# A graph adjacency builder whose loop takes one destination tile a pass instead of two, with its setup moved between engines

## The chip, the cores and the metric

The kernel runs on one core of a Trainium2 chip. The core has five engines that run their own instruction streams: TensorE (PE; its weight loads are shown as PEld), VectorE (DVE), ScalarE (ACT), GpSimd (POOL) and SyncE (SP), which here only issues DMAs. The engines meet at semaphores. The metric is the time of one execution on the device in microseconds (us), lower is better.

## The reference, cut to what matters

Input are 3125 nodes with 256 features and 50000 edges, sorted by destination; the density of edges falls with the number of the node (`dst` is a squared uniform number), so the first nodes have many edges and the last few. Three graph convolutions follow, then a mixture of eight experts:

```python
row = concat(src, arange(N)); col = concat(dst, arange(N))      # edges and a self loop for each node
deg = segment_sum(ones, row)
norm = rsqrt(deg)[row] * rsqrt(deg)[col]
conv(h, W, b) = segment_sum((h @ W)[col] * norm, row) + b       # three times, relu behind each
x = x + conv3(...) @ Wfc + bfc
x = x + experts(layernorm(x))                                   # eight experts, capacity 489, routed by argmax
```

## The kernel before, in words

The kernel turns the edge list into a dense matrix of edge counts, `AT` (3125 x 3125 in f16, 25 tiles of 128 destinations), in the function `adjacency`. The convolutions (`convolutions`) are then matmuls with that matrix, and the experts (`experts`) follow. The change touches `adjacency` alone.

`adjacency` has a setup and a loop.

**Setup.** SP loads the edges. DVE computes for every edge a key (destination times 8 plus the eighth of the sources it falls in) and a low part (the source within that eighth), lines 338 to 343. The matrix is cut into 200 windows of 16 destinations; a window covers 128 keys and 391 low values. DVE finds the first and the last edge tile (128 sorted edges) that touches each window (lines 347 to 359), POOL reduces this over the partitions (line 316), and DVE writes the number of passes and the first edge tile of every window to `ranges` (lines 366 to 371). PE transposes the low parts and the keys (line 481), so that an edge lies on a partition and an edge tile is a column. DVE copies these out of PSUM to `low_of` and `key_of` (lines 361 and 363). POOL writes the constants: an identity (lines 291 to 296), several small ramps (`iota`, lines 297 to 311), and `iota_keys` (line 313), a ramp over 1024 with each value repeated four times, 4096 values a partition. They count up the semaphore `consts_set`, and the others wait for a number of it: a number, not an item, so the order of writing matters.

**Loop.** For a destination tile `d` (128 destinations, 8 windows `q`), ACT has written `near_keys` (line 453): the keys of all edge tiles, less the tile's base, four neighbours side by side; there are two of these, for even and odd tiles (`b`). For each window DVE makes one-hot matrices: one `narrow` (line 385) for the keys of four edge tiles, three `wide` (line 381) for the low parts. PE multiplies them and adds up in PSUM (line 494), ACT copies the window out (line 469), SP sends it to its place in `AT` by DMA (line 284), POOL adds the diagonal (line 323), and PE adds up degrees two tiles behind (line 504). Where a window has more than three edge tiles, an inner loop under an `If` makes four more a time (lines 406 to 417). At the last window of a tile DVE also takes the layer norm statistics of 128 rows of `x` (line 394) and loads the 16 numbers of the next tile's windows from `ranges` into registers (line 390).

On DVE the loop runs over pairs of tiles: the body has the code of an even tile and of an odd tile one after the other, since `b` (which of the two `near_keys`, which of the two sets of registers) is fixed in the code. It takes 12 passes; the 25th tile has its own copy of the code behind the loop. So DVE branches back 11 times. ACT, SP and POOL are written out; PE loops over single tiles.

DVE may be four windows ahead of PE (`RING` is 4; it waits on `win_ready`, line 401), ACT eight ahead of the DMAs (`rows_landed`). DVE starts the loop behind `ranges_set` 4 and `consts_set` 11, PE behind `ranges_set` 4.

Of the kernel before, what the change touches and what calls it, by code (L numbers as in the profile page):

```python
# [23 lines left out]
F16 = mybir.dt.float16  # L24
I32 = mybir.dt.int32
U32 = mybir.dt.uint32
ALU = mybir.AluOpType
# [155 lines left out]
def adjacency(nc, io, t, E, EFULL, EREST):  # L183

    with ExitStack() as ctx:
# [20 lines left out]
        iota_keys = area(WPT * P * KEYS // 2).bitcast(F16).rearrange("p (c g) -> p c g", g=KEYS)  # L206
        near_keys = area(2 * XT * KEYS // 2).bitcast(F16).rearrange("p (b t g) -> p b t g", b=2, g=KEYS)
        iota_row = area(200).bitcast(F16)
        low_of, key_of = area(ET), area(ET)
        stage = area(STAGE * 200).bitcast(F16).rearrange("p (r c) -> p r c", r=STAGE)  # L210
# [24 lines left out]
        ranges = sb("ranges", [P, NW + WPT, 2], I32)  # L235
        key_base = sb("key_base", [P, NT], F32)
        one16 = sb("one16", [P, 2], F16)
        zero16 = sb("zero16", [P, 32], F16)
# [14 lines left out]
        keys_set, turned, reach_set, ranges_set = sem("keys_set"), sem("turned"), sem("reach_set"), sem("ranges_set")  # L253
        keys_near, hots_ready = sem("keys_near"), sem("hots_ready")
        more_ready = [sem(f"more_ready_{g}") for g in range(MORE)]
        more_free = [sem(f"more_free_{half}") for half in range(2)]
# [31 lines left out]
        def _(pool):  # L288
            pool.memset(dst_i[:, 3 * P:4 * P], NOWHERE).then_inc(edges_blank, 1)
            pool.memset(src_i[:, 3 * P:4 * P], NOWHERE).then_inc(edges_blank, 1)  # L290
            pool.memset(ident[:, :], 0.0).then_inc(pool_step, 1)
            pool.wait_ge(pool_step, 1)
            pool.affine_select(out=ident[:, :], in_=ident[:, :], compare_op=ALU.not_equal, fill=1.0, base=0,
                               pattern=[[-1, P]], channel_multiplier=1).then_inc(pool_step, 1)
            pool.wait_ge(pool_step, 2)
            pool.tensor_copy(ident16[:, :], ident[:, :]).then_inc(consts_set, 1)
            pool.iota(win_lo, [[P, NW]], base=0, channel_multiplier=0,
# [7 lines left out]
                      allow_small_or_imprecise_dtypes=True).then_inc(consts_set, 1)  # L305
            pool.iota(iota_row, [[1, 400]], base=0, channel_multiplier=0,
                      allow_small_or_imprecise_dtypes=True).then_inc(consts_set, 1)
            pool.memset(ranges[:, NW:NW + WPT, :], 1).then_inc(consts_set, 1)
            pool.memset(one16[:, :], 1.0).then_inc(consts_set, 1)
            pool.memset(zero16[:, :], 0.0).then_inc(consts_set, 1)  # L310
            pool.iota(key_base[:, :], [[-WPT * P, NT]], base=0, channel_multiplier=0,
                      allow_small_or_imprecise_dtypes=True).then_inc(consts_set, 1)
            pool.iota(iota_keys, [[1, WPT * P], [0, KEYS]], base=0, channel_multiplier=0,
                      allow_small_or_imprecise_dtypes=True).then_inc(consts_set, 1)
            pool.wait_ge(reach_set, 1)
            pool.partition_all_reduce(reach_all, reach_1, P, RMAX).then_inc(reach_set, 1)
            pool.wait_ge(ranges_set, 4)
            pool.memset(AT[:, :, SQ * SC:NP], 0.0).then_inc(consts_set, 1)
# [8 lines left out]
        def _(dve):  # L327
# [20 lines left out]
            then(dve.tensor_reduce(kmax, keys, AX.X, ALU.max))  # L348
            dve.wait_ge(consts_set, 9)
            for b in range(ETB):  # L350
# [8 lines left out]
            dve.tensor_reduce(reach_1, reach, AX.X, ALU.max).then_inc(reach_set, 1)  # L359
            dve.wait_ge(turned, 1)  # L360
            dve.tensor_copy(low_of, prep_ps[:, 0, :]).then_inc(ranges_set, 1)
            dve.wait_ge(turned, 2)
            dve.tensor_copy(key_of, prep_ps[:, 1, :]).then_inc(ranges_set, 1)
            dve.wait_ge(reach_set, 2)
# [5 lines left out]
                              ALU.logical_shift_right).then_inc(ranges_set, 1)  # L370
            dve.tensor_scalar(ranges[:, 0:NW, 1], lo_f, float(XT - KEYS), None, ALU.min).then_inc(ranges_set, 1)
            dve.wait_ge(ranges_set, 4)
            dve.wait_ge(consts_set, 11)
            more = dve.alloc_register("dve_more")
            tile = dve.alloc_register("dve_edge_tile")
            range_regs = [[dve.alloc_register(f"dve_range_{b}_{n}") for n in range(2 * WPT)] for b in range(2)]
            dve.reg_mov(more, 0)
# [4 lines left out]

            def narrow(hots, b, q, t, count):

                return dve.tensor_tensor(hots, iota_keys[:, q * P:(q + 1) * P, 0:count],  # L385
                                         near_keys[:, b, bass.ds(t, 1), 0:count].to_broadcast([P, P, count]),
                                         ALU.is_equal)

            def load_ranges(d, b):
                dve.load(range_regs[b], ranges[0:1, bass.ds(d * WPT, WPT), :].rearrange("p w r -> p (w r)"))  # L390

# [3 lines left out]

            def block(d, b, q):
                n = dve.snap(range_regs[b][2 * q], min_val=1, max_val=XT // MORE + 1)
                first = dve.snap(range_regs[b][2 * q + 1], min_val=0, max_val=XT - KEYS)
                if q == 0:
                    dve.wait_ge(keys_near, d + 1)  # L400
                dve.wait_ge(win_ready, d * WPT + (q + 1))
                narrow(dst_hots[:, q % RING, :, :], b, q, first, KEYS)
                for g in range(GT):
                    last = wide(src_hots[:, q % RING, g, :], first + g)
                last.then_inc(hots_ready, 1)
                with dve.If(n > 1):
                    dve.reg_add(tile, range_regs[b][2 * q + 1], GT)
                    with dve.Fori(1, n):
                        c = dve.snap(more, min_val=0, max_val=NW * (XT // MORE + 1))
                        at = dve.snap(tile, min_val=GT, max_val=XT - MORE)  # L410
                        for half in range(2):
                            dve.wait_ge(more_free[half], c + 1)
                            narrow(dst_more[:, half, :, :], b, q, at + 2 * half, MORE // 2)
                            for g in (2 * half, 2 * half + 1):
                                wide(src_more[:, g, :], at + g).then_inc(more_ready[g], 1)
                        dve.reg_add(tile, tile, MORE)
                        dve.reg_add(more, more, 1)

            def destinations(d, b, last):
                for q in range(WPT):  # L420
                    if q == WPT - 1:
                        statistics(d)
                        if not last:
                            load_ranges(d + 1, 1 - b)
                    block(d, b, q)

            load_ranges(0, 0)
            with dve.Fori(0, NT // 2) as pair:
                for b in range(2):
                    destinations(pair * 2 + b, b, False)  # L430
            destinations(NT - 1, 0, True)
            dve.wait_ge(stats_set, NT)
# [16 lines left out]
        @block.scalar  # L449
        def _(act):  # L450
            def bring_keys_near(d):

                act.activation(near_keys[:, d % 2, :, :],
                               bass.AP(key_of.tensor, key_of.offset, [key_of.ap[0], [1, XT], [1, KEYS]]),
                               ACT.Identity, bias=key_base[:, d:d + 1]).then_inc(keys_near, 1)

            act.wait_ge(consts_set, 10)
            act.wait_ge(ranges_set, 2)
            bring_keys_near(0)
            bring_keys_near(1)  # L460
            for w in range(NW):
                d = w // WPT
                if w % WPT == 2 and 1 <= d < NT - 1:
                    act.wait_ge(hots_ready, d * WPT + 1)
                    bring_keys_near(d + 1)
                act.wait_ge(win_ready, RING + w + 1)
                if w >= STAGE:
                    act.wait_ge(rows_landed[w % STAGE], 16 * (w // STAGE))
                act.activation(stage[:, w % STAGE, 0:SC], win_ps[:, w % WBUF, 0:SC], ACT.Copy).then_inc(win_out, 1)  # L469
            act.wait_ge(roots_set, 1)  # L470
            act.activation(vroot[:, :], var[:, :], ACT.Sqrt).then_inc(roots_set, 1)
            act.wait_ge(roots_set, 3)
            act.activation(root[:, :], deg[:, :], ACT.Sqrt).then_inc(roots_set, 1)

        @block.tensor
        def _(pe):
# [7 lines left out]
            pe.matmul(deg_ps[:, 0:NT], ident16[:, :], zero16[:, 0:NT], start=True, stop=False, skip_group_check=True)  # L484
            pe.wait_ge(ranges_set, 4)
            pe.sem_inc(win_ready, RING)
# [1120 lines left out]
```

## Time and profile before

| what | us |
|---|---|
| median of 3 runs | 1596.85 (1595.46 to 1598.28) |
| the profiled execution, time | 1596.38 |
| its span, first to last instruction | 1594.5 |
| mean granted TensorE clock | 0.929 |
| setup of `adjacency`, to the loop's first instruction on DVE | 34.25 |
| `adjacency`, to the last normalising factor on DVE | 404.6 |

The span is what lies between the first and the last instruction of the program; the 1.88 us beside it lie outside and stay as they are. All times of rows are counted from the start of the span. The profile names an instruction by its engine and line; register, branch and semaphore instructions are not shown, so time that DVE spends on them or waiting for code shows as idle time before its next instruction, in brackets with what the profile takes for the releaser. "issue" there means that it waited for nothing that the profile shows.

### The profile page before, as it was taken

The numbers are of one execution on the slowest core, as the hardware profiler recorded it, in microseconds if no ns is written. First come the engines' busy times: TensorE is split into PE (matmuls) and PEld (weight loads), VectorE is DVE, ScalarE is ACT, GpSimd is POOL, SyncE is SP. The second block draws the span as 40 slices with busy tenths as digits, with TensorE's granted clock in tenths as the row PEclk, the third lists the DMA queues.
The fourth block names the chain that finished last, engine by engine and source line by source line (L and its number), as shares of the span: only waits on it lengthen the run. The fifth ranks groups of instructions, "written<-read, shape, count | busy, mean of one in ns | idle before, by whom it ended". The sixth has DMA issues, their size and how long they took to land. (4 is left out here: it accounts for less than half of the span.)

```text
span 1594.5 us, 25000 instructions
## 1 busy us (share of the span) xinstructions
PE 1380.8 (87%) x7750; PEld 884.3 (55%) x7751; DVE 709.5 (44%) x1978; ACT 405.9 (25%) x684; POOL 206.3 (13%) x233
## 2 busy tenths in 40 slices
PE   1767556566899999999999999999997998699996
PEld 0233333333455575555556865555555887589896
DVE  7988667687510261101002430110102777477674
ACT  1123343344100250101002420110102333064452
POOL 3000000000000120000002400000003332324341
PEclk9987786777899999999999999999998999599998
DMA  0112343444302362201114631210216542134441
GB/s 14 28 45 57 74 84 72 74 77 83 87 16 74 98 196 83 81 0 41 47 63 122 176 112 41 82 41 0 84 50 205 156 125 99 56 121 157 142 150 40
DMA packets 131635, 133.63 MB, mean 84 GB/s; under 512 B 11782, under 2 KB 123490, under 8 KB 130347
## 3 DMA queue, kind: packets, MB, share of 16 engines
q1 hardware_dynamic: 127403, 123.65, 27.6%
q0 software_dynamic: 4096, 8.56, 1.7%
q14 instruction: 98, 0.80, 0.2%
q8 instruction: 38, 0.62, 0.2%
HBM read 69.05 MB, written 46.57 MB: 73 GB/s over the span
## 5 line engine op out<-in xcount | busy, mean ns | idle before, releaser
L1096 PE MATMUL banks<-AT,work 128*128 (+2 forms) x2254 | 430.5, 352 | 0.0
L494 PE MATMUL win_ps<-work 128*128 128x391 f16 x776 | 223.1, 416 | 147.5 <-DVE work L381 135.3
L1096 PEld LDWEIGHTS banks<-AT,work 128*128 (+1 forms) x2254 | 219.2, 97 | 210.1
L804 DVE TENSOR_SCALAR work<-banks,scale 128x446 f32<-128x446 f32 x30 | 20.5, 682 | 478.3 <-PE banks L1102 356.3
L381 DVE TENSOR_SCALAR work<-work 128x391 f16<-128x391 f16 x776 | 207.0, 321 | 0.1
L1113 PE MATMUL banks<-AT,work 128*128 128x446 f16 (+1 forms) x1050 | 199.0, 352 | 0.0
L494 PEld LDWEIGHTS win_ps<-work 128*128 128x128 f16 x776 | 74.0, 119 | 220.4 <-DVE work L381 163.6
L925 ACT ACTIVATE work<-banks,scale 128x447 f32<-128x447 f32 (+1 forms) x40 | 25.3, 632 | 523.5 <-PE banks L1102 371.7
L469 ACT ACTIVATE work<-win_ps 128x391 f16<-128x391 f32 x200 | 96.1, 498 | 234.2 <-PE win_ps L494 232.7
L1113 PEld LDWEIGHTS banks<-AT,work 128*128 128x128 f16 x1050 | 102.1, 97 | 96.4
L774 POOL TENSOR_TENSOR agg_lo<-work,agg_hi 128x512 fp32r<-128x512 f32 (+3 forms) x75 | 80.9, 1080 | 537.6 <-ACT agg_hi L942 530.3
L385 DVE TENSOR_TENSOR work<-work 128x512 f16<-128x512 f16 (+1 forms) x288 | 109.5, 380 | 80.7 <-issue 50.0
L1135 PE MATMUL banks<-w_hi,agg_hi 128*128 128x512 f32 (+1 forms) x250 | 101.8, 407 | 10.3 <-POOL agg_lo L774 10.3
L1135 PE MATMUL banks<-w_lo,agg_hi 128*128 128x512 f32 (+1 forms) x250 | 98.5, 394 | 0.0
L1135 PE MATMUL banks<-w_hi,agg_lo 128*128 128x512 f32 (+1 forms) x250 | 98.5, 394 | 0.0
L870 DVE SCALAR_TENSOR_TENSOR work<-banks,dinv,work 128x512 f32<-128x512 f32 (+1 forms) x75 | 56.2, 749 | 85.6 <-PE banks L1135 84.9
L504 PEld LDWEIGHTS deg_ps<-one,AT 128*128 (+1 forms) x625 | 56.9, 112 | 44.9 <-issue 30.7
L1563 PE MATMUL expert_banks<-xst_parts,w_hi 128*128 128x490 f32 x256 | 79.6, 393 | 1.4 <-issue 1.4
L1581 PE MATMUL expert_banks<-w_hi,hid_hi 128*128 128x256 f32 (+1 forms) x256 | 72.8, 285 | 0.0
L1581 PE MATMUL expert_banks<-w_lo,hid_hi 128*128 128x256 f32 (+1 forms) x256 | 72.0, 281 | 0.0
L1581 PE MATMUL expert_banks<-w_hi,hid_lo 128*128 128x256 f32 (+1 forms) x256 | 71.8, 281 | 0.0
L1506 ACT ACTIVATE AT<-expert_banks,AT 128x489 f32<-128x489 f32 x64 | 42.9, 670 | 85.2 <-PE expert_banks L1563 85.2
(209 smaller groups left out, 1622.5 us busy)
## 6 DMA issues: line engine op xcount, KB each, us to landing
AT<-work SPq DMA_DIRECT2D x200, 97.8 KB, 3.3
AT<-in_L_ffn_w SPq DMA_DIRECT2D x16, 1024.0 KB, 5.9
h_dram<-work SPq DMA_DIRECT2D x48, 256.0 KB, 2.6
work<-agg_dram SPq DMA_DIRECT2D x24, 512.0 KB, 4.1
agg_dram<-work SPq DMA_DIRECT2D x40, 223.0 KB, 2.7
work<-h_dram SPq DMA_DIRECT2D x8, 1088.0 KB
agg_dram<-work SPq DMA_DIRECT2D x30, 223.5 KB, 2.9
rows_dram<-AT SPq DMA_DIRECT2D x24, 256.0 KB
```

The source lines that it names most:

```text
L381: return dve.tensor_scalar(hots[:, 0:SC], iota_row[:, 0:SC], low_of[:, bass.ds(t, 1)], None, ALU.is_equal)
L385: return dve.tensor_tensor(hots, iota_keys[:, q * P:(q + 1) * P, 0:count], near_keys[:, b, bass.ds(t, 1), 0:count].to_broadcast([P, P, cou ...
L469: act.activation(stage[:, w % STAGE, 0:SC], win_ps[:, w % WBUF, 0:SC], ACT.Copy).then_inc(win_out, 1)
L494: return pe.matmul(win_ps[:, q % WBUF, 0:SC], dst_hot, src_hot[:, 0:SC], start=first, stop=last, skip_group_check=True)
L504: mm = pe.matmul(deg_ps[:, s:s + 1], row[:, s * P:(s + 1) * P], one16[:, 0:1], start=False, stop=False, skip_group_check=True)
L774: pool.tensor_tensor(lo[:, 0:k, 0:m], agg_in[tile // LT % 3][:, 0:k, a:a + m], hi[:, 0:k, 0:m].bitcast(F32), ALU.subtract).then_inc(agg_lo ...
L870: dve.scalar_tensor_tensor(out=y_ring[0:m, at % 2, :], in0=banks[0:m, tile % 2, :], scalar=dinv[0:m, tile:tile + 1], in1=bias[0:m, :], op0 ...
L1096: pe.matmul(banks[:, c, 0:CS[c + 1] - CS[c]], parts[n % 2][:, part, bass.ds(d, 1), :].rearrange("p a f -> p (a f)"), AT[:, bass.ds(d, 1), ...
L1113: mm = pe.matmul(banks[:, c, 0:CS[c + 1] - CS[c]], parts[n % 2][:, part, d, :], AT[:, d, CS[c]:CS[c + 1]], start=(d == 0 and part == 0), s ...
L1135: mm = pe.matmul(banks[0:m, tile % 2, :], a[:, kk, 0:m], b[:, kk, :], start=(kk == 0 and b is w_hi and a is hi), stop=(kk == k - 1 and a i ...
L1563: mm = pe.matmul(banks[:, 2 + g % 3, 0:CE], a[:, k, m * P:(m + 1) * P], b[:, k, :], start=(k == 0 and a is w1_hi and b is xst_hi), stop=(k ...
L1581: mm = pe.matmul(banks[0:m, 5 + s % 2, 0:D], a[:, k, s * P:s * P + m], b[:, k, :], start=(k == 0 and a is hid_hi and b is w2_hi), stop=(k ...
```

## The change

- **The loop on DVE** takes one tile a pass, 25 passes, with no separate code for the last. The two `near_keys` lie in one table, the even tiles' first, the odd ones' behind it (400 edge tiles each), and `low_of` is written twice to match. The first edge tile in `ranges` is therefore given an offset of 400 for odd tiles: a new small table `side` (written by POOL) is added in the last instruction of the setup, now a `scalar_tensor_tensor`. There is one set of registers; the last window's two numbers are moved to registers of their own before the next tile's are loaded.
- **`iota_keys`** is no longer written by POOL. POOL's plain ramp `iota_row` grows from 400 to 1024 values, and ACT copies it four times repeated into `iota_keys`.
- **`low_of` and `key_of`** are copied out of PSUM by ACT instead of DVE, which no longer waits for the transposes.
- **The order on POOL**: the ramps that DVE needs come first, the rest of the identity after them. DVE's first wait for constants is for 4 of them instead of 9.

```diff
@@ setup of POOL
             pool.memset(ident[:, :], 0.0).then_inc(pool_step, 1)
+            pool.iota(win_lo, ...); pool.iota(win_hi, ...); pool.iota(tile_no[:, 0:4], ...); pool.iota(tile_no[:, 4:8], ...)
+            pool.iota(iota_row, [[1, WPT * P]], base=0, channel_multiplier=0, ...)
             pool.wait_ge(pool_step, 1)
             pool.affine_select(out=ident[:, :], ...)
             pool.tensor_copy(ident16[:, :], ident[:, :]).then_inc(consts_set, 1)
-            (the five ramps, iota_row with 400 values)
             pool.memset(ranges[:, NW:NW + WPT, :], 1); pool.memset(one16[:, :], 1.0); pool.memset(zero16[:, :], 0.0)
             pool.iota(key_base[:, :], ...)
-            pool.iota(iota_keys, [[1, WPT * P], [0, KEYS]], base=0, channel_multiplier=0, ...)
+            pool.iota(side, [[0, (NT + 1) // 2], [XT, 2], [0, WPT]], base=0, channel_multiplier=0, ...)
@@ setup of DVE
-            dve.wait_ge(consts_set, 9)
+            dve.wait_ge(consts_set, 4)
...
-            dve.wait_ge(turned, 1)
-            dve.tensor_copy(low_of, prep_ps[:, 0, :]).then_inc(ranges_set, 1)
-            dve.wait_ge(turned, 2)
-            dve.tensor_copy(key_of, prep_ps[:, 1, :]).then_inc(ranges_set, 1)
...
-            dve.tensor_scalar(ranges[:, 0:NW, 1], lo_f, float(XT - KEYS), None, ALU.min).then_inc(ranges_set, 1)
-            dve.wait_ge(ranges_set, 4)
             dve.wait_ge(consts_set, 11)
+            dve.scalar_tensor_tensor(out=ranges[:, 0:NW, 1], in0=lo_f, scalar=float(XT - KEYS), in1=side[:, 0:NW],
+                                     op0=ALU.min, op1=ALU.add).then_inc(ranges_set, 1)
+            dve.wait_ge(ranges_set, 2); dve.wait_ge(fields_set, 2); dve.wait_ge(row_set, 1)
@@ loop of DVE
-            load_ranges(0, 0)
-            with dve.Fori(0, NT // 2) as pair:
-                for b in range(2):
-                    destinations(pair * 2 + b, b, False)
-            destinations(NT - 1, 0, True)
+            load_ranges(0)
+            with dve.Fori(0, NT) as d:
+                for q in range(WPT - 1):
+                    block(d, q, range_regs[2 * q], range_regs[2 * q + 1])
+                dve.reg_mov(last_n, range_regs[2 * WPT - 2])
+                dve.reg_mov(last_first, range_regs[2 * WPT - 1])
+                statistics(d)
+                load_ranges(d + 1)
+                block(d, WPT - 1, last_n, last_first)
@@ setup of ACT
-                act.activation(near_keys[:, d % 2, :, :], ...)
+                act.activation(near_keys[:, d % 2 * XT:(d % 2 + 1) * XT, :], ...)
+            act.wait_ge(consts_set, 5)
+            act.activation(iota_keys, iota_row...to_broadcast([P, WPT * P, KEYS]), ACT.Copy).then_inc(row_set, 1)
+            act.wait_ge(turned, 2)
+            act.activation(key_of, prep_ps[:, 1, :], ACT.Copy).then_inc(fields_set, 1)
             act.wait_ge(consts_set, 10)
-            act.wait_ge(ranges_set, 2)
+            act.wait_ge(fields_set, 1)
             bring_keys_near(0)
+            act.activation(low_of.rearrange("p (b t) -> p b t", b=2),
+                           prep_ps[:, 0:1, 0:XT].to_broadcast([P, 2, XT]), ACT.Copy).then_inc(fields_set, 1)
             bring_keys_near(1)
```

POOL and PE, which waited for `ranges_set` 4, now wait for `ranges_set` 2 and `fields_set` 2.

## Rows read from the trace of the kernel before

**Rows 1.** The page's first line.

```profile
span 1594.5 us, 25000 instructions
```

**Rows 2.** Windows of the loop: length, busy us by engine, clock, DMA share, GB/s.

```profile
34.25:160.00 125.75, 91.35 (x413) 39.80 (x413) 113.06 (x462) 30.94 (x53) 3.09 (x5) 0.86 0.16 42
160.00:386.00 226.00, 137.49 (x882) 77.76 (x882) 159.97 (x594) 93.88 (x162) 9.16 (x18) 0.74 0.41 76
```

**Rows 3.** DVE's waits, 34.25 to 160 us, then 160 to 386 us: total, times, longest.

```profile
DVE work L385 <- issue: 6.8, 4, 3.5
...
DVE work L385 <- issue: 43.2, 17, 5.0
DVE work L385 <- PE win_ps L494: 22.5, 19, 1.8
```

**Rows 4.** Timeline of DVE over one pass: start, us, instruction, [idle before].

```profile
257.89 0.43 DVE L394 BATCH_NORM_STATS2 stats<-work 128x256 f32 x1
...
264.76 0.43 DVE L385 TENSOR_TENSOR work<-work 128x512 f16<-128x512 f16 x1 [4.26 <-issue]
...
267.43 0.43 DVE L385 TENSOR_TENSOR work<-work 128x512 f16<-128x512 f16 x1 [1.55 <-PE win_ps L494]
...
273.61 0.41 DVE L394 BATCH_NORM_STATS2 stats<-work 128x256 f32 x1
274.41 0.43 DVE L385 TENSOR_TENSOR work<-work 128x512 f16<-128x512 f16 x1 [0.38 <-issue]
...
282.83 0.41 DVE L394 BATCH_NORM_STATS2 stats<-work 128x256 f32 x1
284.20 0.43 DVE L385 TENSOR_TENSOR work<-work 128x512 f16<-128x512 f16 x1 [0.96 <-PE win_ps L494]
```

**Rows 5.** Timeline of DVE: the statistics of tiles 5, 23 and 24.

```profile
157.34 0.43 DVE L394 BATCH_NORM_STATS2 stats<-work 128x256 f32 x1
...
383.73 0.41 DVE L394 BATCH_NORM_STATS2 stats<-work 128x256 f32 x1
...
395.04 0.43 DVE L394 BATCH_NORM_STATS2 stats<-work 128x6 f32<-128x256 f32 x1 [1.10 <-DMA work<-in_x]
```

**Rows 6.** Instruction fetches (packets, MB), 261 to 286.5, 282.9 to 284, 62 to 64 us.

```profile
q14 instruction: 6, 0.05, 0.9%
...
q14 instruction: 1, 0.01, 2.6%
...
q14 instruction: 1, 0.01, 1.6%
```

**Rows 7.** Timeline of DVE in the inner loop of tile 0's window 5.

```profile
63.08 0.28 DVE L385 TENSOR_TENSOR work<-work 128x256 f16<-128x256 f16 x1
...
63.74 0.28 DVE L385 TENSOR_TENSOR work<-work 128x256 f16<-128x256 f16 x1
```

**Rows 8.** Timeline of all engines over the setup.

```profile
9.39 0.28 POOL L293 TENSOR_SCALAR_AFFINE_SELECT ident<-ident 128x128 f32<-128x128 f32 x1 [8.12 <-issue]
...
10.67 0.47 POOL L306 IOTA work<- 128x400 f16 x1
...
11.36 8.67 POOL L313 IOTA work<- 128x4096 f16 x1
11.40 8.82 DVE L352 TENSOR_SCALAR AT<-AT 128x200 f32<-128x200 f32 x1 [1.89 <-POOL key_base L311]
...
20.07 0.44 DVE L353 TENSOR_SCALAR AT<-AT 128x200 f32<-128x200 f32 x1
...
31.68 3.15 ACT L453 ACTIVATE work<-work,key_base 128x1600 f16<-128x1600 f32 x2
...
34.25 0.43 DVE L385 TENSOR_TENSOR work<-work 128x512 f16<-128x512 f16 x1 [2.04 <-ACT work L453]
```

**Rows 9.** Timeline of PE: one window at either clock.

```profile
389.13 1.17 PE L494 MATMUL win_ps<-work 128*128 128x391 f16 x3 [1.86 <-DVE work L381]
...
392.93 0.67 PE L494 MATMUL win_ps<-work 128*128 128x391 f16 x3
```

More of the change, by code:

```diff
@@ L206, in adjacency @@
         iota_keys = area(WPT * P * KEYS // 2).bitcast(F16).rearrange("p (c g) -> p c g", g=KEYS)
-        near_keys = area(2 * XT * KEYS // 2).bitcast(F16).rearrange("p (b t g) -> p b t g", b=2, g=KEYS)
-        iota_row = area(200).bitcast(F16)
-        low_of, key_of = area(ET), area(ET)
+        near_keys = area(2 * XT * KEYS // 2).bitcast(F16).rearrange("p (t g) -> p t g", g=KEYS)
+        iota_row = area(WPT * P // 2).bitcast(F16)
+        low_of, key_of = area(2 * XT), area(ET)
         stage = area(STAGE * 200).bitcast(F16).rearrange("p (r c) -> p r c", r=STAGE)
@@ L236, in adjacency @@
         key_base = sb("key_base", [P, NT], F32)
+        side = area((NT + 1) * WPT)
         one16 = sb("one16", [P, 2], F16)
@@ L254, in adjacency @@
         keys_near, hots_ready = sem("keys_near"), sem("hots_ready")
+        row_set, fields_set = sem("row_set"), sem("fields_set")
         more_ready = [sem(f"more_ready_{g}") for g in range(MORE)]
@@ L291, in _ @@
             pool.memset(ident[:, :], 0.0).then_inc(pool_step, 1)
[L292 to L296, printed above, removed]
             pool.iota(win_lo, [[P, NW]], base=0, channel_multiplier=0,
@@ L305, in _ @@
                       allow_small_or_imprecise_dtypes=True).then_inc(consts_set, 1)
-            pool.iota(iota_row, [[1, 400]], base=0, channel_multiplier=0,
+            pool.iota(iota_row, [[1, WPT * P]], base=0, channel_multiplier=0,
                       allow_small_or_imprecise_dtypes=True).then_inc(consts_set, 1)
+            pool.wait_ge(pool_step, 1)
+            pool.affine_select(out=ident[:, :], in_=ident[:, :], compare_op=ALU.not_equal, fill=1.0, base=0,
+                               pattern=[[-1, P]], channel_multiplier=1).then_inc(pool_step, 1)
+            pool.wait_ge(pool_step, 2)
+            pool.tensor_copy(ident16[:, :], ident[:, :]).then_inc(consts_set, 1)
             pool.memset(ranges[:, NW:NW + WPT, :], 1).then_inc(consts_set, 1)
@@ L312, in _ @@
                       allow_small_or_imprecise_dtypes=True).then_inc(consts_set, 1)
-            pool.iota(iota_keys, [[1, WPT * P], [0, KEYS]], base=0, channel_multiplier=0,
+            pool.iota(side, [[0, (NT + 1) // 2], [XT, 2], [0, WPT]], base=0, channel_multiplier=0,
                       allow_small_or_imprecise_dtypes=True).then_inc(consts_set, 1)
@@ L316, in _ @@
             pool.partition_all_reduce(reach_all, reach_1, P, RMAX).then_inc(reach_set, 1)
-            pool.wait_ge(ranges_set, 4)
+            pool.wait_ge(ranges_set, 2)
+            pool.wait_ge(fields_set, 2)
             pool.memset(AT[:, :, SQ * SC:NP], 0.0).then_inc(consts_set, 1)
@@ L370, in _ @@
                               ALU.logical_shift_right).then_inc(ranges_set, 1)
-            dve.tensor_scalar(ranges[:, 0:NW, 1], lo_f, float(XT - KEYS), None, ALU.min).then_inc(ranges_set, 1)
-            dve.wait_ge(ranges_set, 4)
             dve.wait_ge(consts_set, 11)
+            dve.scalar_tensor_tensor(out=ranges[:, 0:NW, 1], in0=lo_f, scalar=float(XT - KEYS), in1=side[:, 0:NW],
+                                     op0=ALU.min, op1=ALU.add).then_inc(ranges_set, 1)
+            dve.wait_ge(ranges_set, 2)
+            dve.wait_ge(fields_set, 2)
+            dve.wait_ge(row_set, 1)
             more = dve.alloc_register("dve_more")
             tile = dve.alloc_register("dve_edge_tile")
-            range_regs = [[dve.alloc_register(f"dve_range_{b}_{n}") for n in range(2 * WPT)] for b in range(2)]
+            range_regs = [dve.alloc_register(f"dve_range_{n}") for n in range(2 * WPT)]
+            last_n, last_first = dve.alloc_register("dve_last_n"), dve.alloc_register("dve_last_first")
             dve.reg_mov(more, 0)
@@ L381, in wide, with narrow, load_ranges @@
                 return dve.tensor_scalar(hots[:, 0:SC], iota_row[:, 0:SC], low_of[:, bass.ds(t, 1)], None, ALU.is_equal)
-            def narrow(hots, b, q, t, count):
+            def narrow(hots, q, t, count):
                 return dve.tensor_tensor(hots, iota_keys[:, q * P:(q + 1) * P, 0:count],
-                                         near_keys[:, b, bass.ds(t, 1), 0:count].to_broadcast([P, P, count]),
+                                         near_keys[:, bass.ds(t, 1), 0:count].to_broadcast([P, P, count]),
                                          ALU.is_equal)
-            def load_ranges(d, b):
-                dve.load(range_regs[b], ranges[0:1, bass.ds(d * WPT, WPT), :].rearrange("p w r -> p (w r)"))
+            def load_ranges(d):
+                dve.load(range_regs, ranges[0:1, bass.ds(d * WPT, WPT), :].rearrange("p w r -> p (w r)"))
             def statistics(d):
@@ L394, in statistics, with block @@
                 dve.bn_stats(stats[:, bass.ds(d, 1), :].rearrange("p a s -> p (a s)"), x_tile).then_inc(stats_set, 1)
-            def block(d, b, q):
-                n = dve.snap(range_regs[b][2 * q], min_val=1, max_val=XT // MORE + 1)
-                first = dve.snap(range_regs[b][2 * q + 1], min_val=0, max_val=XT - KEYS)
+            def block(d, q, n_reg, first_reg):
+                n = dve.snap(n_reg, min_val=1, max_val=XT // MORE + 1)
+                first = dve.snap(first_reg, min_val=0, max_val=2 * XT - KEYS)
                 if q == 0:
@@ L401, in block @@
                 dve.wait_ge(win_ready, d * WPT + (q + 1))
-                narrow(dst_hots[:, q % RING, :, :], b, q, first, KEYS)
+                narrow(dst_hots[:, q % RING, :, :], q, first, KEYS)
                 for g in range(GT):
@@ L406, in block @@
                 with dve.If(n > 1):
-                    dve.reg_add(tile, range_regs[b][2 * q + 1], GT)
+                    dve.reg_add(tile, first_reg, GT)
                     with dve.Fori(1, n):
                         c = dve.snap(more, min_val=0, max_val=NW * (XT // MORE + 1))
-                        at = dve.snap(tile, min_val=GT, max_val=XT - MORE)
+                        at = dve.snap(tile, min_val=GT, max_val=2 * XT - MORE)
                         for half in range(2):
                             dve.wait_ge(more_free[half], c + 1)
-                            narrow(dst_more[:, half, :, :], b, q, at + 2 * half, MORE // 2)
+                            narrow(dst_more[:, half, :, :], q, at + 2 * half, MORE // 2)
                             for g in (2 * half, 2 * half + 1):
@@ L417, in block @@
                         dve.reg_add(more, more, 1)
[L419 to L425, printed above, removed]
-            load_ranges(0, 0)
-            with dve.Fori(0, NT // 2) as pair:
-                for b in range(2):
-                    destinations(pair * 2 + b, b, False)
-            destinations(NT - 1, 0, True)
+            load_ranges(0)
[7 more added lines that the diff above has]
+                block(d, WPT - 1, last_n, last_first)
             dve.wait_ge(stats_set, NT)
@@ L451, in bring_keys_near @@
             def bring_keys_near(d):
-                act.activation(near_keys[:, d % 2, :, :],
+                act.activation(near_keys[:, d % 2 * XT:(d % 2 + 1) * XT, :],
                                bass.AP(key_of.tensor, key_of.offset, [key_of.ap[0], [1, XT], [1, KEYS]]),
                                ACT.Identity, bias=key_base[:, d:d + 1]).then_inc(keys_near, 1)
+            act.wait_ge(consts_set, 5)
+            act.activation(iota_keys, iota_row.rearrange("p (c o) -> p c o", o=1).to_broadcast([P, WPT * P, KEYS]),
+                           ACT.Copy).then_inc(row_set, 1)
+            act.wait_ge(turned, 2)
+            act.activation(key_of, prep_ps[:, 1, :], ACT.Copy).then_inc(fields_set, 1)
             act.wait_ge(consts_set, 10)
-            act.wait_ge(ranges_set, 2)
+            act.wait_ge(fields_set, 1)
             bring_keys_near(0)
+            act.activation(low_of.rearrange("p (b t) -> p b t", b=2),
+                           prep_ps[:, 0:1, 0:XT].to_broadcast([P, 2, XT]), ACT.Copy).then_inc(fields_set, 1)
             bring_keys_near(1)
@@ L484, in _ @@
             pe.matmul(deg_ps[:, 0:NT], ident16[:, :], zero16[:, 0:NT], start=True, stop=False, skip_group_check=True)
-            pe.wait_ge(ranges_set, 4)
+            pe.wait_ge(ranges_set, 2)
+            pe.wait_ge(fields_set, 2)
             pe.sem_inc(win_ready, RING)
```

## The prediction

> **What bounds the kernel now.** I read the table of windows first, because the change touches only the first 400 us of a span of 1594.5 us [rows 1]. In the loop's steady part, from 160 to 386 us, VectorE is busy for 159.97 of 226 us and TensorE for 137.49 at a mean granted clock of 0.74, a mixture of its two levels, 1.2 and 2.4 GHz [rows 2]. VectorE is the fullest engine, but 66 us are missing from it. Before 160 us, where the inner loops run, only 12.7 us of 125.75 are. So the question is what VectorE waits for in the steady part.
>
> Its list of waits says: 43.2 us for "issue", nothing the profile shows, 17 times and up to 5.0 us, and 22.5 us put down to TensorE [rows 3]. The timeline of one pass shows where [rows 4]. The pass starts at 264.76 with 4.26 us of nothing in front of it; there the loop has branched back. The second window, at 267.43, waits 1.55 us more. It is put down to TensorE, which is hardly true: VectorE may be four windows ahead and has just stood still. Between these gaps windows run without idle time. I take both gaps for one thing: the code at the head of the loop is not on the engine any more and must be fetched, first one piece, then the next.
>
> The table of DMA traffic bears this out: in one pass six packets come in on the instruction queue, 0.05 MB in all, so 8 KB each, and the sixth only at the second tile's statistics, at 283 us [rows 4, 6]. I read them so: the first in the 4.26 us gap, the second as the engine starts on that piece, and each further one as it enters the next. So a pass of two tiles touches five pieces and has one fetched ahead, and when it branches back the first piece has been overwritten.
>
> The statistics of tiles 5 to 23 lie at 157.34 and 383.73: 226.4 us for 18 tiles, 25.15 us a pair [rows 5]. The two halves of a pair are unlike: 15.72 us from the odd tile's statistics to the even one's (257.89 to 273.61), with the branch in it, and 9.22 us from the even one's to the odd one's (to 282.83), without [rows 4].
>
> The setup is read from the timeline: VectorE's first comparison (L352) takes 8.82 us beside POOL's ramp of 4096 values, 8.67 us, and the operation of the same shape behind it takes 0.44 [rows 8]. It doesn't finish while POOL writes that ramp.
>
> **The change part by part.**
>
> *The loop's code is halved, the back branches go from 11 to 24.* What counts is whether they cost 4 us or nothing. From the second window (267.43, where its piece is waited for) to the odd tile's statistics (282.83, the sixth fetch) the engine goes through three whole pieces, some 14.7 windows of code: about 4.9 windows a piece, less than two pieces a tile. A loop of one tile (starting in the middle of the first piece, as now; the setup's code is shorter by an instruction or so) then touches three pieces, and a fourth is fetched ahead. How many does the engine keep? At least three: the fetch at 62 to 64 us falls into the inner loop of window 5 of tile 0, which runs over that border and back, and its beat of 0.66 us shows no gap [rows 6, 7]: the piece left, the one entered and the one fetched ahead are all there. At most five, since after six the first is lost. Four is needed; of three, four and five, two do. I take it that the back branch becomes free.
>
> The Trainium skill, "Runtime: NRT & Kernel Launch", section "Instruction fetch mechanics", says that most engines hold 32 KiB of code, and that a taken branch to a target outside the current two pages must wait for a fetch. With pieces as in the trace, 32 KiB would be just the four that are needed; the two-page rule by itself would have every pass miss, which is the first rival's sum. The trace speaks of 8 KB packets where that page has blocks of 16 KiB, and its inner loop keeps three.
>
> *What a tile then takes.* Lower bound: 9.22 us, the half without branch. But there the load of the next registers is half hidden (0.38 us of idle time before the last window, against 0.96 in the odd tile [rows 4]), and TensorE has had the 4 us break to catch up. Nearest is the one place where two tiles follow a tile without a break: from 383.73 to 395.04, less the 1.10 us wait for the last short load of x, 10.21 us [rows 5]. With 0.3 us for the branch and two register moves on top, 10.5 is the upper bound. 9.22 with the later load is 9.8; I take 9.9. Eighteen tiles: 178.2 us instead of 226.4, so **-48.2** (from -60.4 at 9.22 to -37.4 at 10.5).
>
> *The early tiles.* Two of the 11 branches lie before 160 us; "issue" there is 6.8 us in four gaps [rows 3]. **-5** (-6.5 to -4; something goes to the branch itself). The last tile had no branch before and gains nothing.
>
> *The ramp leaves POOL.* VectorE was ready at 9.51 (11.40 less 1.89 of waiting) and got through L352 at 20.2 [rows 8]. Now it waits for four small ramps. Either POOL's 8.12 us of nothing before its first select [rows 8] stays with the select: then the ramps are done early and VectorE starts at 9.5, -10.2 less about 0.5 for POOL's small writes in its way. Or it moves to the first ramp: VectorE starts at about 10.1 and stands beside `iota_row`, now 1024 values, 1.2 us at the rate of the row with 400 values and 2.2 at that of 4096, so until 12.3: -7.9, less 1 for the small writes. The last instruction of the setup reads a second tensor; at the price of two like L353 that is 0.4 more at most. I take **-8** (-9.9 to -6.2).
>
> *What ACT takes over costs nothing if it is early.* 4096 values at the 3.15 us for 3200 of L453 are 4.0 us; with key and low copies (each under 1.6) and the first `near_keys`, ACT that starts at 12.3 at the latest is done by about 21.5. VectorE, whose loop starts 8 us earlier, gets to these waits at about 24 (34.25 - 2.04 - 8). The cover is 2.5 us; were it gone, the whole loop stands behind these waits and starts that much later. VectorE's two PSUM copies went under POOL's reduction and give nothing. The 2.04 us before the first window follow the register load and stay.
>
> *What is late next.* TensorE, which needs 0.67 us for a window at the high clock and 1.17 at the low [rows 9], and the DMAs: share 0.41 at 12.6 us a tile [rows 2], 0.52 at 9.9, so they hold; the wait for x in the last tile stays.
>
> Sum against the profiled execution: 1596.4 - 48.2 - 5 - 8 = **1535 us**; that execution is 0.5 us under the median of the runs shown, so nothing is added. Own range of this case: 1520 (-60.4, -6.5, -9.9) to 1549 (-37.4, -4, -6.2).
>
> **The rivals.** *Every pass misses* (slower). If the engine keeps only three pieces, or looks back only one, the piece fetched ahead pushes out the loop's head each time. Against it: the upper limit of five, and no gap in the inner loop; for it: nothing shows a jump back over two pieces that hits. It decides as soon as fewer than four are kept. A tile would then take the 15.72 us of the half with the branch: 18 x 15.72 = 283, +56.6; three more misses of about 3 us among the early tiles, +9, one before the last tile, +6; the setup -8: 1660. With only the first gap of 4 us coming back, 13 more of them, +53 - 8: 1641.
>
> *The code stays, but TensorE becomes the bound.* With VectorE always ahead, each tile costs TensorE its 1.86 us gap at the start, and if the clock stays at the low level eight windows of 1.17 us: 11.2 us a tile [rows 9], 18 x 11.2 = 201.6, -24.8 - 5 - 8: 1559. Against it: without VectorE's breaks TensorE idles less, and the row at 392.93 is back at 0.67 us four us after such a gap.
>
> *Setup only.* Branches as dear in sum as now by some other cost, 1580 to 1595.
>
> **How the numbers follow.** The forecast has 0.70, TensorE as the bound 0.10, the misses 0.17, the rest 0.03. The range reaches from 1520 to 1562, over the forecast's own range and the second rival, and leaves out the misses and the rest. A difference under 0.2% (3 us) can't be told from none here. Faster 0.81, same 0.02, slower 0.17.
>
> **What the profile after would show.** Right: no "issue" gap of 4 us at a tile's first window from the second pass on, hardly any packets on the instruction queue from there to the loop's end, statistics 9.5 to 10.2 us apart, first window at about 26 us, no long L352. Wrong: packets in each tile and gaps of 4 us 24 times (first rival), or no packets but waits on `win_ps` in each tile and over 10.5 us (second), or a first window that waits for ACT.

## The result, and the profile after

The changed kernel takes 1532.64 us (median of 4 runs, 1532.40 to 1534.22), the kernel before 1597.42 beside it: ratio 0.9598, 95% interval 0.9582 to 0.9615, so 64.8 us or 4.0% less. The forecast was 1535 in a range of 1520 to 1562. The page of the profiled execution begins:

```profile
span 1530.7 us, 25032 instructions
...
q14 instruction: 29, 0.24, 0.1%
```

The second line is the instruction queue over the whole program: 29 packets of 8 KB, where the kernel before has 98. There, one pass of the loop alone took 6 [rows 6].

The same two stretches as in [rows 2], early tiles and steady tiles (tile 5 to 23), and VectorE's waits in the second:

```profile
24.12:139.00 114.88, 87.74 (x409) 38.65 (x409) 111.41 (x459) 29.80 (x51) 3.07 (x5) 0.91 0.17 43
139.00:317.00 178.00, 131.28 (x871) 74.74 (x870) 161.31 (x593) 92.74 (x160) 10.37 (x18) 0.77 0.60 94
```

```profile
DVE work L388 <- PE win_ps L501: 13.5, 28, 0.8
DVE work L388 <- issue: 2.8, 10, 0.3
```

VectorE's work in the steady stretch is the same (161 us against 160), but the stretch is 178 us long and not 226, and of 66 us without work 16.7 are left. The longest wait is 0.8 us; the 43.2 us of "issue" [rows 3] are 2.8.

VectorE's timeline shows where the tiles' statistics lie, and what is left to wait for in one tile (the last two lines are tile 24, the last):

```profile
138.65 0.42 DVE L397 BATCH_NORM_STATS2 stats<-work 128x256 f32 x1
...
188.11 0.43 DVE L388 TENSOR_TENSOR work<-work 128x512 f16<-128x512 f16 x1 [0.67 <-PE win_ps L501]
189.51 0.42 DVE L388 TENSOR_TENSOR work<-work 128x512 f16<-128x512 f16 x1 [0.28 <-issue]
...
197.01 0.42 DVE L397 BATCH_NORM_STATS2 stats<-work 128x256 f32 x1
198.18 0.42 DVE L388 TENSOR_TENSOR work<-work 128x512 f16<-128x512 f16 x1 [0.76 <-PE win_ps L501]
...
317.37 0.41 DVE L397 BATCH_NORM_STATS2 stats<-work 128x256 f32 x1
...
328.23 0.43 DVE L397 BATCH_NORM_STATS2 stats<-work 128x256 f32 x1 [0.60 <-DMA work<-in_x]
329.98 0.42 DVE L388 TENSOR_TENSOR work<-work 128x512 f16<-128x512 f16 x1 [1.32 <-PE win_ps L501]
```

From 138.65 to 317.37 are 178.7 us for 18 tiles, 9.93 us each, where [rows 5] gave 226.4. The branch back now stands in front of the window at 189.51, and costs 0.28 us, where it was 4.26 and 1.55 more at the next window [rows 4]. What remains, 0.67 us in front of a tile's last window, comes right behind the load of 16 registers.

The setup, from the timeline of all engines:

```profile
8.03 0.30 POOL L294 IOTA AT<- 128x200 f32 x1 [6.75 <-issue]
...
8.70 0.98 POOL L303 IOTA work<- 128x1024 f16 x1
9.18 0.71 DVE L355 TENSOR_SCALAR AT<-AT 128x200 f32<-128x200 f32 x1
...
9.71 3.62 ACT L457 ACTIVATE work<-work 128x4096 f16<-128x4096 f16 x1 [7.64 <-POOL work L303]
...
16.17 1.62 ACT L452 ACTIVATE work<-work,key_base 128x1600 f16<-128x1600 f32 x1
...
17.08 1.82 DVE L362 TENSOR_REDUCE AT<-AT 128x400 f32<-128x1600 f32 x1
...
24.12 0.42 DVE L388 TENSOR_TENSOR work<-work 128x512 f16<-128x512 f16 x1 [2.01 <-issue]
```

VectorE's first comparison (L355) takes 0.71 us and not 8.82 [rows 8], and the loop starts at 24.12 instead of 34.25.

### The profile page after: what moved, and what is told of

Read it like the earlier page. It is cut to its first block and busy times, and to the rows that moved or that the text cites. A ratio compares the mean times of both kernels' runs of the same rounds, so it can differ in the third digit from the quotient of the medians.

```text
span 1530.7 us, 25032 instructions
## 1 busy us (share of the span) xinstructions
PE 1374.7 (90%) x7750; PEld 881.3 (58%) x7751; DVE 701.8 (46%) x1976; ACT 411.6 (27%) x687; POOL 199.7 (13%) x233
## 3 DMA queue, kind: packets, MB, share of 16 engines
q0 software_dynamic: 4096, 8.56, 1.8%
## 5 line engine op out<-in xcount | busy, mean ns | idle before, releaser
L501 PE MATMUL win_ps<-work 128*128 128x391 f16 x776 | 218.1, 410 | 89.0 <-DVE work L384 74.5
```

What stands on the lines that cost most here:

```text
L501: return pe.matmul(win_ps[:, q % WBUF, 0:SC], dst_hot, src_hot[:, 0:SC], start=first, stop=last, skip_group_check=True)
```

## The experiments

Each is an edit of the changed kernel and was timed beside the kernel before.

**Two tiles a pass again.** The setup, the single table and the single set of registers stay; only the loop's length goes back.

```diff
-            with dve.Fori(0, NT) as d:
-                (one tile d)
+            with dve.Fori(0, NT // 2) as pair:
+                for b in range(2):
+                    one_tile(pair * 2 + b)
+            one_tile(NT - 1)
```

> The changed kernel with its own setup, registers and table, but with two tiles' code in a pass again (12 passes, the last tile behind the loop). Theory (code fetch): the pass is again longer than what the engine keeps, 11 gaps of about 4 us and as many of about 1.6 come back, statistics of an odd and the next even tile about 15.8 us apart; loop +55 us, time 1580 to 1592. Rival (the loop gained by its simpler code or by the setup, not by its length): no gaps, time under 1545.

1585.37 us (0.9928 of before, 0.9911 to 0.9945). The gaps are back, at the same two places; VectorE's timeline over a pass:

```profile
220.70 0.43 DVE L397 BATCH_NORM_STATS2 stats<-work 128x256 f32 x1
...
227.50 0.43 DVE L388 TENSOR_TENSOR work<-work 128x512 f16<-128x512 f16 x1 [4.17 <-issue]
...
230.13 0.42 DVE L388 TENSOR_TENSOR work<-work 128x512 f16<-128x512 f16 x1 [1.50 <-PE win_ps L506]
...
236.31 0.42 DVE L397 BATCH_NORM_STATS2 stats<-work 128x256 f32 x1
```

15.61 us from an odd tile's statistics to the next one's. So the loop's length is worth 1585.4 - 1532.6 = 52.7 us, and everything else in the change 12.7 (1598.03 beside this run, less 1585.37).

**Is it the length of the code, and where is the limit?** Code that never runs, at the end of each pass; the test never holds.

```diff
                 block(d, WPT - 1, last_n, last_first)
+                never = dve.snap(last_n, min_val=1, max_val=XT // MORE + 1)
+                with dve.If(never > XT // MORE):
+                    for _ in range(40):      # and 80
+                        dve.memset(var[:, 0:1], 0.0)
```

> The changed kernel with 40 instructions more in each pass, under a condition that never holds, so they are jumped over and only lengthen the loop's code (226 to about 269 instructions, with the test itself). Theory (pieces of 128 instructions, four kept): the loop still touches three pieces and one is fetched ahead, so no gap: 1533 to 1539, the extra being the test, at most 0.25 us a tile. Rival (what counts is the length as such, two pages of 128): the changed kernel would have missed already; any gap here says that the border lies elsewhere.

> The same with 80 instructions that are never run (about 309 a pass). Theory (four pieces kept): the loop's end now lies in a fourth piece, a fifth is fetched ahead and pushes out the first; each of 24 branches back waits about 4 us and the second window about 1.6: time 1630 to 1670, five fetches or more a tile. Rival (five pieces kept): no gap, 1533 to 1540 as with 40.

With 40: 1534.39 us (0.9601, 0.9585 to 0.9617), as the changed kernel. With 80: 1667.31 us (1.0435, 1.0417 to 1.0453), 4% slower than the kernel before. Nothing more is computed. VectorE's timeline with 40, then with 80:

```profile
228.34 0.42 DVE L397 BATCH_NORM_STATS2 stats<-work 128x256 f32 x1
229.11 0.42 DVE L388 TENSOR_TENSOR work<-work 128x512 f16<-128x512 f16 x1 [0.35 <-PE win_ps L505]
230.77 0.43 DVE L388 TENSOR_TENSOR work<-work 128x512 f16<-128x512 f16 x1 [0.54 <-issue]
238.16 0.42 DVE L397 BATCH_NORM_STATS2 stats<-work 128x256 f32 x1
```

```profile
223.55 0.42 DVE L397 BATCH_NORM_STATS2 stats<-work 128x256 f32 x1
...
231.17 0.43 DVE L388 TENSOR_TENSOR work<-work 128x512 f16<-128x512 f16 x1 [5.72 <-issue]
...
233.38 0.43 DVE L388 TENSOR_TENSOR work<-work 128x512 f16<-128x512 f16 x1 [1.08 <-issue]
...
239.57 0.42 DVE L397 BATCH_NORM_STATS2 stats<-work 128x256 f32 x1
```

And the instruction queue from 139 to 317 us: the changed kernel, then two tiles a pass, then 80.

```profile
q14 instruction: 5, 0.04, 0.1%
```

```profile
q14 instruction: 47, 0.39, 0.9%
```

```profile
q14 instruction: 58, 0.48, 1.4%
```

The 40 cost 0.54 us in front of the first window instead of 0.28 (the test), and no fetch; this run's queue shows the same 5 packets. The 80 cost 5.72 and 1.08 us in each tile of 16.02 us, and in one tile, from 258 to 274 us, five packets come in: four pieces touched and one ahead. So the limit lies between 40 and 80 instructions more; the loop with its 226 is inside.

An estimate from the rows puts it there too. A window's code has 27 instructions, and the 14.7 windows that go to three pieces in the trace of before [rows 4, 6] give about 130 a piece. With two tiles and with 80 the second gap stands in front of the second window, so a border lies about one window behind the loop's head, and three pieces reach to about 27 + 2 x 130 = 287 instructions of the loop: more than the 269 with 40, fewer than the 309 with 80. Three pieces touched and one ahead are kept, four and one are not: four are kept.

**The ramp on GpSimd again.**

```diff
-            act.wait_ge(consts_set, 5)
-            act.activation(iota_keys, iota_row...to_broadcast([P, WPT * P, KEYS]), ACT.Copy).then_inc(row_set, 1)
             (POOL, behind side)
+            pool.iota(iota_keys, [[1, WPT * P], [0, KEYS]], base=0, channel_multiplier=0, ...).then_inc(row_set, 1)
```

> The changed kernel with the repeated ramp written by GpSimd again, behind its other constants, and not by ScalarE. Theory (a VectorE instruction does not finish while GpSimd writes this ramp): the ramp starts at about 11 us, one VectorE instruction of 0.5 us takes 8 or more, first window at about 32 us, time 1539 to 1543. Rival (what gained was only that VectorE no longer waits for the later constants): VectorE's instructions run on beside the ramp, time 1532 to 1535.

1540.84 us (0.9644, 0.9628 to 0.9660), 8.2 more than the changed kernel. The timeline:

```profile
8.64 0.69 DVE L353 TENSOR_REDUCE AT<-AT 128x4 f32<-128x512 f32 x1
8.72 0.98 POOL L303 IOTA work<- 128x1024 f16 x1
...
11.12 8.66 POOL L317 IOTA work<- 128x4096 f16 x1
11.38 8.59 DVE L357 TENSOR_SCALAR AT<-AT 128x200 f32<-128x200 f32 x1
...
19.82 0.44 DVE L358 TENSOR_SCALAR AT<-AT 128x200 f32<-128x200 f32 x1
...
32.19 0.43 DVE L390 TENSOR_TENSOR work<-work 128x512 f16<-128x512 f16 x1 [2.01 <-issue]
```

The comparison that starts beside the ramp does not finish until it is written. Here it is another one than in the kernel before (the second round of the comparisons), and it takes 8.59 us all the same. This is not so for every VectorE instruction: the reduction at 8.64 ran beside the ramp of 1024 values in 0.69 us, as the same reduction does without a ramp beside it in the kernel before (L348).

**The copies out of PSUM on VectorE again.**

```diff
             dve.tensor_reduce(reach_1, reach, AX.X, ALU.max).then_inc(reach_set, 1)
+            dve.wait_ge(turned, 2)
+            dve.tensor_copy(key_of, prep_ps[:, 1, :]).then_inc(fields_set, 1)
+            dve.tensor_copy(low_of.rearrange("p (b t) -> p b t", b=2), ...).then_inc(fields_set, 1)
             (ACT's two copies go)
```

> The changed kernel with low_of and key_of copied out of PSUM by VectorE again, behind its last reduction, and not by ScalarE. Theory (these copies lie under GpSimd's reduction over the partitions, 1.7 us in which VectorE has nothing else): within 1.5 us of the changed kernel, first window at 24 to 25 us. Rival (moving them earned part of the 10 us of the setup): 1 to 2 us slower, first window at 25.5 or later.

1533.32 us (0.9592, 0.9575 to 0.9610): no difference. The timeline:

```profile
17.98 1.82 DVE L362 TENSOR_REDUCE AT<-AT 128x400 f32<-128x1600 f32 x1
19.72 0.68 DVE L364 COPY work<-prep_ps 128x512 f32<-128x512 f32 x1
19.94 1.49 POOL L318 PARTITION_ALL_REDUCE AT<-AT  x1 [7.87 <-DVE AT L362]
20.32 0.98 DVE L365 COPY work<-prep_ps 128x800 f32<-128x800 f32 x1
...
25.02 0.42 DVE L392 TENSOR_TENSOR work<-work 128x512 f16<-128x512 f16 x1 [2.01 <-issue]
```

The first window comes 0.9 us later than in the changed kernel, but so does the reduction ahead of the copies (17.98 and 17.08); from it to the first window are 7.04 us in both. The copies lie under GpSimd's reduction.

**What holds a tile at 9.93 us.** TensorE loads its 16 registers at the start of a tile, and its first window then comes late; VectorE loads its own before the last window. The loads themselves, in the changed kernel and then with VectorE's in halves (shortest, median and longest, in ns):

```profile
L393 DVEq TENSOR_LOAD <-ranges x26: 1107/1111/1361, 22.2 to 328.4; - x26
```

```profile
L392 DVEq TENSOR_LOAD <-ranges x51: 595/606/878, 22.6 to 317.6; - x51
```

Two edits, alone and together:

```diff
 (TensorE)
-                pe.load(range_regs, ranges[0:1, bass.ds(d * WPT, WPT), :]...)
+                    if q == WPT - 1:
+                        pe.reg_mov(last_n, range_regs[2 * q])
+                        load_ranges(d + 1)
 (VectorE)
-                (moves of the last window's two numbers, load_ranges(d + 1) in front of window 7)
+                    if q == 2: load_half(d, 1)          # windows 4 to 7 of this tile
+                    if q == 6: load_half(d + 1, 0)      # windows 0 to 3 of the next
```

> The changed kernel with TensorE's load of the next tile's registers in front of its last window instead of at the start of the next tile. Theory (what keeps a tile at 9.93 us and not at 9.3 is TensorE's gap of about 2 us at each tile's start: VectorE waits for it at windows 4 and 5, loses its lead, and then stands 0.67 us in its own register load): tiles of 9.3 to 9.5 us, time 1518 to 1526. Rival (TensorE's gap is hidden, VectorE sets the pace by itself): 1531 to 1534.

> The changed kernel with VectorE's register load in two halves, in front of windows 2 and 6, and no register moves. Theory (the 0.67 us in front of the last window is the wait for 16 registers; half of it is shorter and falls where VectorE has a lead): tiles of 9.4 to 9.6 us, time 1522 to 1528. Rival (a load costs the same whatever its size, and is paid twice): 1533 to 1540.

> Both edits together. If each takes its own part of the 0.7 us a tile above the floor: 1514 to 1522. If they take the same part: as the better of the two, within 2 us.

1523.19 us (0.9529, 0.9513 to 0.9545), 1525.02 (0.9542, 0.9526 to 0.9558) and together 1522.57 (0.9521, 0.9505 to 0.9537). Each helps alone, together they give no more that can be told from the spread: they take the same part. VectorE's waits from 139 to 308 us add up to 15.2 us in the changed kernel, and to 8.9, 9.0 and 9.2 in these three. TensorE's timeline at a tile's start, changed kernel, then with the early load:

```profile
232.11 0.69 PE L501 MATMUL win_ps<-work 128*128 128x391 f16 x3 [2.07 <-DVE work L384]
```

```profile
245.04 0.69 PE L501 MATMUL win_ps<-work 128*128 128x391 f16 x3 [1.47 <-issue]
...
246.46 0.68 PE L501 MATMUL win_ps<-work 128*128 128x391 f16 x3 [0.47 <-DVE work L384]
```

TensorE still waits for its load, now 1.47 us in front of the tile's last window; only the gap at the next tile's start is gone. The statistics of tiles 5 and 23 lie at 138.60 and 308.18 with the early load, 9.42 us a tile, and at 139.60 and 310.17 with the halves, 9.48. How TensorE's gap lengthens VectorE's own register wait, through the lost lead, is argued, not shown.

**The last x earlier.** With the early load the last tile takes 12.3 us, and its statistics wait 2.53 us for x.

```diff
 (SyncE)
-                if d:
-                    sp.wait_ge(stats_set, d); sp.dma_start(x_tile, x of tile d)
                 for q in range(WPT):
+                    if q == WPT - 1 and d + 1 < NT:
+                        sp.wait_ge(stats_set, d + 1); sp.dma_start(x_tile, x of tile d + 1)
                     sp.wait_ge(win_out, d * WPT + q + 1)
```

> TensorE's early register load as before, and SyncE issues the next tile's rows of x in front of the last window's DMA instead of behind it. Theory (the last tile's statistics waited for x, whose DMA was issued too late; the tile took 12.3 us instead of 9.4): the last tile falls to 10.5 to 11.5 us, time 1520 to 1523. Rival (the x load is slow by itself, or the last window's DMA now comes late and takes the gain): 1523 or more.

> Both register loads and the earlier load of x. Theory: the wait for x of 3.1 us before the last statistics falls to 1.5 to 2, time 1519 to 1522. Rival: as without, 1522 to 1524.

1522.01 us (0.9527, 0.9514 to 0.9540) and 1520.94 (0.9520, 0.9507 to 0.9533), the lowest times here. The gain over the versions without it, 1.2 and 1.6 us, lies inside the intervals and is not shown as a gain. The wait itself goes in the first (its last statistics are at 317.39, 8.9 us behind those of tile 23) and falls from 3.08 to 1.99 us in the second.

## Why the prediction was right

*The loop's code.* Forecast -48.2 us for 18 tiles, measured 226.4 - 178.7 = -47.7; a tile was put at 9.9 us and takes 9.93. The row that decided the size was the one place in the trace of before with two tiles in a row without a break (10.21), taken together with the unbroken half of a pass. That four pieces are kept was a choice among three, four and five; the never-run code shows that it is four. One reading was loose: the loop's head does not lie in the middle of a piece but about one window in front of a border. From the middle, three pieces would have reached to about 65 + 2 x 130 = 325 instructions, and the 80 would have been free.

The Trainium skill, "Runtime: NRT & Kernel Launch", section "Instruction fetch mechanics", puts 32 KiB on most engines; the runs with 40 and 80 agree with that sum, four of the 8 KB packets. Its rule of a window of two pages, read as the prediction read it, with the trace's 8 KB pieces as the pages, does not hold for VectorE here: the one-tile loop goes back over two borders in 0.28 us. By that reading the time would have been the slow rival's.

*The early tiles.* Forecast -5, measured 34.25 to 157.34 against 24.12 to 138.65, 123.1 - 114.5 = -8.6. The mechanism was right, the term too small, and outside its bounds of 4 and 6.5: I counted the first gaps (6.8 us of "issue") and left some of it to the branch. Those gaps gave back 6.3 us ("issue" is 2.5 us after, 2.0 of them in front of the first window). What the sum left out are the waits put down to TensorE, here from 34.25 to 157.34 us before and from 24.12 to 139 us after:

```profile
DVE work L385 <- PE win_ps L494: 4.1, 7, 1.1
```

```profile
DVE work L388 <- PE win_ps L501: 2.1, 4, 0.8
```

*The setup.* Forecast -8 with bounds of 6.2 and 9.9, measured 34.25 - 24.12 = -10.1, just past the bound. The mis-sized term is the ramp of 1024 values: put at 1.2 to 2.2 us, it took 0.98, and VectorE met only its second half, 0.71 us for a comparison that takes 0.44 [rows 8]. GpSimd's stall did move to the first ramp, as the dearer of the two cases had it, but it ended at 8.03 and not at 9.39. Of the 10.1 us, 0.4 are no part of the change: the edges were there earlier in this execution (VectorE's first instruction on them, L341, is at 5.02, L338 before at 5.39). ScalarE's part was done at 17.8 us, 6 us before VectorE's first window; the copies alone are worth nothing, as argued.

*What was not foreseen.* About 2.6 us are given back behind the loop. The last tile, which had its own code without a register load, now has one, 1.32 us; from the statistics of tile 23 to the end of the degrees the stretch grew from 18.4 to 19.4 us. Another 1.6 us are lost between the end of this stage and the end of the program (65.4 us ahead there, 63.8 at the end). Why stays open; it is less than the runs of the kernel before differ by among themselves (1595.46 to 1598.28). The terms add up: 10.1 + 8.6 + 47.7 - 1.0 - 1.6 = 63.8, the difference of the spans. That the total came so near the forecast is in part luck: the setup gave 2.1 us and the early tiles 3.6 us more than forecast, and the 2.6 us lost behind the loop took back about half of that.

*The rivals.* The misses came in no tile; 80 instructions that never run bring them, at 1667 us close to the 1660 worked out for them. Setup only: no, the loop's length alone is worth 52.7 us. TensorE as the bound: in part. It is not at 11.2 us a tile, but taking the load out of its start of a tile earns 9.5 us over the whole program (a steady tile falls from 9.93 to 9.42 us), a cost which the prediction had inside the 10.21 row without naming it.

## What to carry to other kernels

Idle time for "issue" at the head of a hardware loop, with packets on the instruction queue in each pass, was code being fetched again here; in your own case, count the loop's instructions, those that are jumped over too, and see whether the packets stop when it gets shorter. A loop near that limit is fragile: 80 instructions that never ran cost 135 us here. When such a gap goes, look at what sets the pace then: here the register loads of two engines, where moving either one is worth another 8 to 10 us.

## What the runs showed of the hardware

- VectorE kept four pieces of its code, 8 KB packets of about 130 instructions by the estimate above. In the steady tiles a branch back inside them cost 0.28 us of idle time in front of the next window, outside them 4.0 to 5.0 us, and with the 80 instructions, where two packets came in during the gap and not one, 5.0 to 5.8 us.
- A ramp of 1024 values took GpSimd 0.98 us, one of 4096 with each value four times 8.66. A VectorE comparison that started beside the long ramp took 8.59 and 8.82 us instead of 0.44. ScalarE wrote the same 4096 by a repeated read in 3.62 us, and VectorE went on beside it.
- A load of 16 registers took VectorE 1.11 us, one of eight 0.61 (medians).
